# Delta heads: the output's norm factor formed between two halves of M, and the outputs scaled between the attention masks

### What is the reference?

```python
diff = g[..., :, None] - g[..., None, :]
decay = jnp.where(tri, jnp.exp(jnp.where(tri, diff, 0.0)), 0.0)
M = jnp.where(tri_s, jnp.einsum('bhnci,bhndi->bhncd', k_b, k) * decay, 0.0)
Tinv = jax.scipy.linalg.solve_triangular(eye + M, eye, lower=True)
u = Tinv @ v_b
w = Tinv @ (k_b * jnp.exp(g)[..., None])
attn_loc = jnp.where(tri, jnp.einsum('bhnci,bhndi->bhncd', q, k) * decay, 0.0)
...
v_new = u_i - w_i @ S
o_i = qg_i @ S + a_i @ v_new
...
og = o * jax.nn.silu(z)
og = og * jax.lax.rsqrt(jnp.mean(og * og, -1, keepdims=True) + EPS) * norm_w
return og.reshape(B, T, -1) @ W_out
```

### Which lines change?

On VectorE the call that forms the factor of the previous head's second chunk moves from behind M's four groups to between the second and the third. On GpSimd the call that scales the two outputs with this factor moves from behind the four attention masks to between the second and the third. No operation is added or removed; the code of the heads' last outputs, after the loop, stays as it was.

```diff
@@ VectorE, in body: the loop over M's groups
         for g in range(NG):
             ...
                     last = dve.scalar_tensor_tensor(out=unit(M[g], b), in0=unit(E[g], b),
                                                     scalar=s2[p][:, a, m:m + 1], in1=unit(KKm[c], b),
                                                     op0=ALU.mult, op1=ALU.mult)
             last.then_inc(m_ready, 1)
-        if prev:
-            output_scaled(prev, 1)
+            if prev and g == 1:
+                output_scaled(prev, 1)
@@ GpSimd, in body: the loop over the attention masks
         for g in range(NG):
             ...
             pool.tensor_tensor(at[g][:, :], E[g][:, :], KQm[c][:, :], ALU.mult).then_inc(at_ready, 1)
-        if prev:
-            output_factor(prev, 1)
+            if prev and g == 1:
+                output_factor(prev, 1)
```

### What did one profiled run look like?

One profiled execution on the slowest core, in us unless ns is written; L12 is line 12 of the kernel. 1 busy time (PEld: TensorE's weight loads), 2 busy tenths in 40 slices (PEclk: granted clock), 3 DMA queues, 4 the chain that ended last, 5 costly groups with the idle time before them and its releaser, 6 DMA issues. The chain is left out here.

```text
span 2556.2 us, 41404 instructions
## 1 busy us (share of the span) xinstructions
PE 2280.7 (89%) x14516; PEld 1921.2 (75%) x14516; DVE 1560.2 (61%) x2819; ACT 1338.1 (52%) x3209; POOL 636.1 (25%) x393
## 2 busy tenths in 40 slices
PE   4799999999999998998999886799979998899978
PEld 2588778778877877877887875588756664799966
DVE  5756775775685576576568524655456666655553
ACT  4365655565665565655656552233235553566642
POOL 0332341442343234144234301000033442100010
PEclk9799999999999999999999897799989998899988
DMA  2101101111210110120120000211011000000010
GB/s 99 51 22 54 42 24 53 48 26 45 58 42 23 55 42 23 54 58 10 51 58 17 5 9 11 65 48 48 7 29 30 26 19 30 1 0 0 0 36 17
DMA packets 144870, 85.45 MB, mean 33 GB/s; under 512 B 85492, under 2 KB 123382, under 8 KB 144696
## 3 DMA queue, kind: packets, MB, share of 16 engines
q1 hardware_dynamic: 144696, 83.23, 11.5%
HBM read 77.82 MB, written 5.37 MB: 33 GB/s over the span
## 5 line engine op out<-in xcount | busy, mean ns | idle before, releaser
L750 ACT ACTIVATE d_padded<-d_f 64x256 f32<-64x256 f32 x512 | 193.8, 379 | 243.2 <-PE d_f L587 232.3
L783 ACT ACTIVATE d_KX<-d_y 128x512 f32<-128x512 f32 x256 | 152.9, 597 | 154.2 <-PE d_y L649 154.2
L1116 POOL TENSOR_TENSOR d_fb<-d_fb,k_minus_half 128x8 f32<-128x8 f32 x32 | 53.7, 1677 | 482.4 <-DVE d_fb L975 482.4
L2177 ACT ACTIVATE y_e<-y_s,y_nmax 128x256 f32<-128x256 f32 x256 | 119.0, 470 | 101.9 <-DVE y_nmax L2251 101.9
L2251 DVE TENSOR_REDUCE y_nmax<-y_s 128x2 f32<-128x512 f32 x128 | 88.6, 692 | 108.8 <-PE y_s L1181 108.8
L611 PE MATMUL d_f<-a_w_z,k_xnT 128*128 128x256 f32 x512 | 120.9, 391 | 17.3 <-ACT d_z L763 12.7
L2097 PEld LDWEIGHTS y_o<-y_v,y_pT 128*128 128x128 f32 x1024 | 125.6, 193 | 14.0 <-issue 12.9
L611 PEld LDWEIGHTS d_f<-a_w_z,k_xnT 128*128 128x128 f32 x512 | 96.6, 193 | 47.8 <-ACT d_z L763 18.4
L2097 PE MATMUL y_o<-y_v,y_pT 128*128 (+1 forms) x1024 | 129.8, 253 | 1.4 <-ACT y_pT L2188 1.3
L1134 POOL TENSOR_TENSOR d_at<-d_E,d_KX 128x512 f32<-128x512 f32 x64 | 121.6, 1930 | 4.9 <-DVE d_KX L1002 4.9
L1032 DVE TENSOR_TENSOR d_prod<-d_inv,d_prob 128x1 f32<-128x1 f32 (+14 forms) x240 | 113.4, 472 | 11.2 <-DMA d_prob<-scr_d 3.5
(11 more groups left out here) (425 smaller groups left out, 6477.9 us busy)
## 6 DMA issues: line engine op xcount, KB each, us to landing
d_g_row<-g_rows SPq DMA_DIRECT2D x32, 512.0 KB, 4.5
a_w_k<-W_qkvz SPq DMA_DIRECT2D x16, 512.0 KB, 5.0
a_w_q<-W_qkvz SPq DMA_DIRECT2D x16, 512.0 KB, 5.9
a_w_v<-W_qkvz SPq DMA_DIRECT2D x16, 512.0 KB, 6.9
a_w_z<-W_qkvz SPq DMA_DIRECT2D x16, 256.0 KB, 3.4
d_w_out<-W_out SPq DMA_DIRECT2D x16, 256.0 KB, 2.9
f_w<-W1T SPq DMA_DIRECT2D x22, 128.0 KB, 2.2
f_w<-W3T SPq DMA_DIRECT2D x22, 128.0 KB, 2.3
```

Source lines behind the costliest of these rows:

```text
L750: last = act.activation(padded[j % NCB][64 * half:64 * (half + 1), 2 * (f % 2) + i, TAPS - 1:], front.bank(s, f)[64 * i:64 * (i + 1), half ...
L783: act.activation(out[:, :], ybank[a][:, :], ACT.Copy).then_inc(y_read[a], 1)
L2177: last = act.activation(e[p][:, m, :], scored.bank(s, b)[:, c * T:(c + 1) * T], ACT.Exp, bias=nmax[p][:, 2 * b + c:2 * b + c + 1], accum_o ...
```

### What were the times without the change?

| what | value |
|---|---|
| median of 3 runs (lowest to highest) | 2554.12 us (2553.01 to 2554.63) |
| the profiled execution's own time, and its span | 2558.52 us, 2556.2 us |
| mean granted clock of TensorE | 0.947 |
| TensorE matmuls, weight loads busy | 2280.7 us (89%), 1921.2 us (75%) |
| VectorE busy | 1560.2 us (61%) |
| ScalarE busy | 1338.1 us (52%) |
| GpSimd busy | 636.1 us (25%) |

### What was predicted before the run?

The prediction took VectorE's chain to end TensorE's second wait, so about 1.4 us a head gained at the first is mostly given back; allowing 0.1 us a head, 1 to 2 us in all, it forecast 2553 us, between 2542 and 2562.

### What happened to the run time?

The edit hardly moved the run time (+0.38%).

The changed kernel takes 2566.4 us (median of 8, 2560.17 to 2570.35) against 2554.38 us before: a ratio of 1.0038, with a 95% interval of 1.0024 to 1.0053. The ratio is an estimate over all the runs and not the quotient of the two medians (1.0047), which lies in its interval. The change makes the kernel slower, by about 9.7 us (6.1 to 13.5, the ratio's share of 2554.38 us). The profiled execution took 2566.98 us, its span is 2564.9 us, and the mean granted clock 0.946.

A forecast was written before the change was run, and what follows sets the result against it.

The forecast's parts named there:

- the chain keeps all its operations, so the gain is mostly given back there: At TensorE's second wait, ended by VectorE's chain through the substitution: about 1.4 us a head gained earlier is mostly lost.
- how the factor meets GpSimd: VectorE's factor amid M hardly waits for GpSimd's power; allowed 0.1 us a head, 1 to 2 us in all.
- Two smaller readings: In each head's first part: the scaling comes 7.81 / 2 = 3.9 us earlier; the 16 heads lie some 94 us apart.
- TensorE's wait for scaled outputs: TensorE's first wait in each head, 22.8 us over 16 times, would go away, about 1.4 us a head.
- The store of M's blocks: After M, the store starts about 1.2 us later but stays hidden; VectorE had waited only once, 3.5 us.
- The feared stall of the factor on the power: Strongest way to slower: VectorE stalls 0.6 us in 15 heads, 9 us, giving 2563 us; slower had chance 0.18.

### Why was the prediction wrong?

**The measured cause.** The kernel became slower because GpSimd's scalings moved ahead of two attention masks, and so other GpSimd operations meet VectorE's first convolution. With GpSimd's half of the change alone the kernel took 1.0056 (1.0035 to 1.0077) times its time, with VectorE's half alone 1.0007 (0.9991 to 1.0023). With the scaling one mask later, behind three masks, it took 1.0009 (0.9996 to 1.0022) times, and the stretch of a head from M's first operation to TensorE's first product with the inverted blocks was back at its old length (33.67 us, against 33.69 before and 33.93 with the change). That the move causes the loss is shown by these runs; the meeting described next accounts for 3.5 us of the 9.7, and where the rest comes from stays open.

**How it works.** The two engines take turns. In the trace a VectorE operation on two SBUF tensors, or the convolution's first one (0.74 us alone), does not run beside a GpSimd operation on 128x512 values (a mask, a scaling, an operation on the off-diagonal part C), but waits for its end. The Trainium skill's page "SBUF — State Buffer", section "SBUF: two separate sides", describes such turns: VectorE and GpSimd share a port pair as "an exclusive lock, not a bandwidth split", held for a whole instruction. The trace agrees here: the substitution's multiplications of 0.16 to 0.18 us last 1.00 to 1.22 us beside C's operations. It shows no such turns beside the power on 128x8 values: M's operations keep their 0.35 us while it runs. The value scaling reads its main operand from PSUM and does not stop GpSimd: beside it the scalings took 2.03 us for two, against 4.00 where they met the convolution.

So its 2.47 us are where GpSimd works at no cost to VectorE. Before, two masks, 1.23 us from one to the next, filled them exactly, and the convolution's first operation ran free. After the change what is left of the second mask and both scalings share them: that is 1.09 + 2.0 us, and the first operation waits 1.36 - 0.74 = 0.62 us. The other three then meet a mask, a mask and a C (2.17 or 2.18 us each, against 1.28 alone), where they had met a mask and two scalings (2.17, 1.94, 1.94). The convolution takes 7.99 us instead of 6.90. One operation on C fewer is left for the substitution, which gives back 0.84 us. What remains is 0.25 us a head, 3.5 us over heads 2 to 15, and it lies on the path: VectorE's chain ends TensorE's wait for the inverted blocks.

**The step that failed.** It was "the chain keeps all its operations, so the gain is mostly given back there", with 1 to 2 us allowed for how the factor meets GpSimd. The operations did stay, but not their lengths. The prediction weighed only the factor's meeting with GpSimd, which did not change (1.23 us in both), and took the convolution and the substitution as fixed: their change stood in the sum at nothing, and measured +1.09 and -0.84 us a head. The timeline before showed the convolution's operations at 1.94 us or more beside GpSimd, and 1.28 us elsewhere. Of the gain that was to be mostly given back nothing is left: with the scaling behind three masks, where the stretch stays and the outputs still come early, the kernel gained nothing that shows. This step explains the sign of the outcome, but only 3.5 us of its size.

Two smaller readings were off without weight in the sum. The scalings began 3.05 us earlier behind M's start and not 3.9 (6.53 us against 9.58), since the 7.81 us of the four masks hold the first one's wait for M. And the heads are 91 us apart on average, not 94.

**What held.** TensorE's wait for scaled outputs fell from 22.8 to 6.7 us, and the time was spent again: 18.5 us of waits for ScalarE's copies of the outputs (0.6 before) and 6.6 us more for the inverted blocks. The store of M's blocks came later and stayed hidden: VectorE waited for them once in both, 3.5 and 4.7 us. The feared stall of the factor on the power, 9 us that would have made 2563, did not come: VectorE waited 16.8 us in all for the power before and after. That these 2563 us were near the measured 2566.4 is luck.

**What stays open.** The stretch accounts for 3.5 of the 8.7 us between the two profiled spans, and for 3.5 of a measured 9.7 (6.1 to 13.5); with the scaling alone moved it is 5.0 of 14.3 (8.9 to 19.7). So some microseconds beyond the stretch come with the move. In the two profiles 3.8 us within these heads lie behind the stretch, where TensorE's granted clock falls from 2.4 to 1.2 GHz for a while, late in 32 matmuls of one column each or just behind them, and not in the same heads of every execution. The same eight microseconds of one head, 54 to 62 us behind its M; columns are window, length, busy us and counts of PE, PEld, DVE, ACT, POOL, then granted clock, DMA share, GB/s. Before:

```profile
686.79:690.79 4.00, 4.00 (x36) 4.00 (x37) 2.33 (x5) 1.12 (x2) 2.17 (x1) 1.00 0.01 4
690.79:694.79 4.00, 4.00 (x37) 4.00 (x36) 2.81 (x5) 2.46 (x5) 0.73 (x1) 1.00 0.58 163
```

After:

```profile
689.05:693.05 4.00, 4.00 (x28) 4.00 (x29) 2.10 (x5) 0.40 (x1) 1.93 (x1) 0.72 0.01 4
693.05:697.05 4.00, 4.00 (x31) 4.00 (x31) 3.05 (x6) 1.99 (x4) 0.97 (x1) 0.85 0.52 118
```

The clocks of 0.72 and 0.85 are means over both levels: from 691 to 694 us it is 0.50, which is 1.2 GHz. TensorE's 16 matmuls behind the 32 took 2.03 us before and 3.63 after:

```profile
688.19 2.03 PE L649 MATMUL d_y<-d_vpp,d_TdT 128*128 128x128 f32 x16
...
690.69 3.63 PE L649 MATMUL d_y<-d_vpp,d_TdT 128*128 128x128 f32 x16
```

That is nearly the whole difference of this head behind the stretch: from there to the next head's M it took 53.86 us before and 55.47 after. Two of these 14 heads had no such fall in this place before, none after, and in all 14 the time at 1.2 GHz behind the stretch was 78.5 us before and 88.7 after. The part behind the stretch, summed over these heads, is 801.2 us before and 805.0 after. But it is 806.6 us (92.2 of them at 1.2 GHz) with the factor alone moved and 807.1 (95.6) with the scaling behind three masks, where the stretch is unchanged and the time too within the noise, and 803.1 (81.9) with the scaling alone moved, the slowest of the three; so one profile proves no effect of the change. The mean granted clock of all executions does not tell them apart either: 0.944 with the change, and 0.944 with the factor alone and with the scaling behind three masks, against 0.946 and 0.947 for the kernel before beside those two. Nor does a delay as such multiply: 1.11 us put into the stretch of every head, 17.7 us in all, cost 21.5 (14.1 to 29.1). Whether the new order adds some microseconds through the clock on average, or in another way, was not settled.

### What carries over to other kernels?

Where VectorE and GpSimd run side by side, moving an operation on one changes the lengths of those on the other. Read which operations meet in the timeline, redo that pairing for the new order, and price each from rows where the same operation runs beside such a partner and alone. Put GpSimd's longest work beside VectorE operations that do not stop it, here the value scaling, which reads its main operand from PSUM. An engine that loses a wait gains nothing if another chain ends its next wait: here, with the scaling behind three masks, TensorE waited 15 us less for the scaled outputs, and no time was gained.

### What did the runs show of the hardware?

Who comes first can weigh more than the lengths do. M's 16 operations took 4.29 us when the first began 0.06 us ahead of GpSimd's power, and the mask behind it waited until they were done. With the power 0.19 us ahead, in the changed kernel with the substitution's first multiplication left out, they spread over 13.0 us (8 in 4.21 us, 8 in 8.79), with GpSimd's operations between. The profile before has the sign of it in its first head, where no outputs wait from a head before and GpSimd starts with the masks, 0.43 us ahead of M:

```profile
84.52 5.08 POOL L1134 TENSOR_TENSOR d_at<-d_E,d_KX 128x512 f32<-128x512 f32 x4 [4.88 <-DVE d_KX L1002]
...
84.95 10.98 DVE L1013 SCALAR_TENSOR_TENSOR d_M<-d_E,d_s,d_KX 128x128 f32<-128x128 f32 x16
```

There the same 16 operations took 10.98 us. M's start to the substitution's end still took only 27.42 us, against 26.45 in the later heads, because the convolution (4.70 us instead of 6.90) and the substitution then met no GpSimd operation. Why a mask gets its turn between M's operations in one case and not in the other is not settled.
